# Second cross-attention: POOL makes the masked copies of q, and TensorE turns the next inputs between lowered scores and values

**Profiler page.** The page is one execution under the profiler, slowest core; times in us unless marked ns, Lnnn a source line. Parts: engine busy times, 40 slices in busy tenths (PEclk is TensorE's granted clock), DMA queues, the critical chain, the costliest instruction groups (busy, mean ns, idle before and its releaser), DMA issues. The chain is left out here.

```text
span 1421.4 us, 38198 instructions
## 1 busy us (share of the span) xinstructions
PE 1297.0 (91%) x14582; PEld 904.0 (64%) x14582; DVE 1060.6 (75%) x2617; ACT 943.5 (66%) x2499; POOL 689.1 (48%) x848
## 2 busy tenths in 40 slices
PE   4999999689999998897999999979979988889999
PEld 3666666357777776464677777755656666657776
DVE  4799998588888886674888888857647767676655
ACT  2556666489888887335888888853357777765433
POOL 4455555398888886115788888832210211100000
PEclk9999999999999999898999999989989999999999
DMA  8200000000000000000000000002110000000000
GB/s 222 84 3 3 3 3 3 2 1 5 5 6 5 5 5 5 4 1 0 1 6 5 5 5 5 5 5 63 30 31 3 3 2 3 3 2 9 16 15 23
DMA packets 36421, 21.56 MB, mean 15 GB/s; under 512 B 13149, under 2 KB 35218, under 8 KB 35986
## 3 DMA queue, kind: packets, MB, share of 16 engines
q1 hardware_dynamic: 36242, 19.13, 5.2%
HBM read 12.85 MB, written 2.10 MB: 11 GB/s over the span
## 5 line engine op out<-in xcount | busy, mean ns | idle before, releaser
L1185 ACT ACTIVATE w_prob_l<-w_score_bank_l,w_bias_l,w_inv_norm_l 128x128 f32<-128x128 f32 x512 | 226.1, 471 | 5.6 <-DVE w_bias_l L1047 5.5
L1114 POOL TENSOR_TENSOR w_half_turn_l<-w_raw_l,w_rot_s_l 128x256 f32<-128x256 f32 x256 | 204.4, 828 | 39.6 <-ACT w_raw_l L1157 39.6
L1131 POOL TENSOR_TENSOR w_inv_norm_l<-w_clipped_l,minus_half 128x16 f32<-128x16 f32 x64 | 204.2, 3191 | 5.8 <-ACT w_prob_l L1185 0.6
L1043 DVE TENSOR_REDUCE w_negmax_l<-w_score_bank_l 128x8 f32<-128x1024 f32 x64 | 78.4, 1224 | 78.4 <-PE w_score_bank_l L1280 78.4
L1237 PE MATMUL w_qk_bank_l<-w_qkv,w_hT_l 128*128 128x512 f32 x256 | 124.5, 610 | 11.1 <-DVE w_rot_l L1022 7.4
L323 DVE TENSOR_REDUCE n_negmax<-n_q_low 128x8 f32<-128x1024 f32 x64 | 78.3, 1224 | 68.8 <-PE n_q_low L770 68.8
L1185 ACT ACTIVATION_READ_ACCUMULATOR w_prob_l<-w_score_bank_l,w_bias_l,w_inv_norm_l 128x1 f32 x512 | 112.4, 220 | 0.0
L1708 DVE SCALAR_TENSOR_TENSOR x_all<-x_y,x_weight,x_all 128x128 f32<-128x128 f32 x256 | 72.0, 344 | 44.7 <-PE x_y L1818 44.4
L609 ACT ACTIVATE n_prob<-n_q_low 128x512 f32<-128x512 f32 x128 | 72.6, 594 | 42.1 <-PE n_q_bank L830 42.1
L1120 POOL TENSOR_TENSOR w_prob_l<-w_prob_l,w_inv_sum_l 128x512 f32<-128x512 f32 x64 | 66.5, 1040 | 67.7 <-DVE w_inv_sum_l L1054 67.7
L453 POOL TENSOR_SCALAR n_var_eps<-n_mv 128x8 f32<-128x8 f32 (+1 forms) x16 | 3.2, 200 | 197.0 <-DVE n_mv L307 167.9
(11 more groups left out here) (231 smaller groups left out, 3924.1 us busy)
## 6 DMA issues: line engine op xcount, KB each, us to landing
mask<-in_mask SPq DMA_DIRECT2D x4, 512.0 KB, 7.3
out<-x_all SPq DMA_DIRECT2D x8, 256.0 KB, 2.3
before<-z_all SPq DMA_DIRECT2D x16, 127.0 KB
x_all<-in_x SPq DMA_DIRECT2D x3, 512.0 KB, 7.8
ctx_all<-in_ctx SPq DMA_DIRECT2D x3, 512.0 KB, 7.0
w_qkv<-in_L_ffn_wqkv SPq DMA_DIRECT2D x2, 768.0 KB
e_w<-in_L_ffn_w SPq DMA_DIRECT2D x2, 512.0 KB
mask<-neg_mask SPq DMA_DIRECT2D x2, 512.0 KB, 5.4
```

The source lines that it names most:

```text
L1043: dve.tensor_reduce(negmax[u][:, :], score_bank[:, :].rearrange("p (h k) -> p h k", h=WH), AX.X, ALU.max, negate=True).then_inc(s["max_rea ...
L1114: last = pool.tensor_tensor(half(half_turn, t), half(raw, 1 - t), table, ALU.mult)
L1131: pool.tensor_tensor(inv_norm[u][:, :], clipped[u][:, :], g["minus_half"][:, 0:2 * WH], ALU.pow).then_inc(s["inv_norm_ready"], 1)
L1185: last = act.activation(prob[u][:, slot, :], score_bank[:, slot * P:(slot + 1) * P], ACT.Exp, scale=inv_norm[u][:, head:head + 1], bias=bi ...
```

**Timings so far.**

| what | before |
|---|---|
| time, median of 3 runs (lowest, highest) | 1424.69 us (1424.59, 1430.66) |
| the profiled execution's time, and its span | 1423.23 us, 1421.4 us |
| PE, DVE, ACT, POOL busy over the span | 1297.0, 1060.6, 943.5, 689.1 us |
| 1100 to 1140 us: PE, DVE, ACT, POOL busy of 40.00 us | 36.15, 27.81, 30.77, 9.71 us |
| 1180 to 1220 us: PE, DVE, ACT, POOL busy of 40.00 us | 35.52, 30.83, 30.40, 6.85 us |
| granted TensorE clock in both stretches | 1.00 |

**Task.**

```python
x = x + L0_xattn(_layernorm(x), ctx)
x = x + L0_ffn(_layernorm(x))            # two layers, local attention and a gated MLP
x = x + L1_xattn(_layernorm(x), ctx, ctx, mask, ...)
x = x + L1_ffn(_layernorm(x))            # 8 experts, top 2, and a shared one

def _L1_xattn_ref(query, key, value, mask, Wq, bq, Wk, bk, Wv, bv, Wo, bo):
    B, S, D, H = (2, 256, 128, 16)       # B and S follow the inputs: 32 and 128
    DK = D // H
    Q = _split_heads(query @ Wq.T + bq)
    K = _split_heads(key @ Wk.T + bk)
    V = _split_heads(value @ Wv.T + bv)
    scores = jnp.einsum('bhqd,bhkd->bhqk', Q, K) / math.sqrt(DK)
    scores = jnp.where(mask == 0, jnp.float32(-1000000000.0), scores)
    attn = jax.nn.softmax(scores, axis=-1)
    out = jnp.einsum('bhqk,bhkd->bhqd', attn, V)
    return out.transpose(0, 2, 1, 3).reshape(...) @ Wo.T + bo
```

**Patch.** In the second cross-attention ScalarE writes the scaled q once into `qk`, beside k, and POOL multiplies it with the head mask into the four copies `qm`, as it does in the first cross-attention. TensorE's order in a slot becomes scores, projections, outputs, lowered scores, inputs turned, values, turned z, turned shift. The waits that guarded `x_bank` ahead of the turned inputs move to the projection, and turned z and turned shift wait for the copy of the turned inputs. ScalarE takes the turned inputs after the first of its four exponentials, and the shift and turned z after the third.

```diff
-            q_gain, q_bias = sb("q_gain", [P, 4]), sb("q_bias", [P, 4])
+            q_bias = sb("q_bias", [P, 1])
...
 (POOL, slot)
                 else:
+                    if within(i - 1, NSEQ):
+                        lay_out_q(i - 1)
                     if within(i + 5, NSEQ):
                         sum_x(i + 5)
...
 (ACT, take_qk)
-                for v in range(4):
-                    act.activation(qm[u][:, v, :], x_bank[:, 0:P], ACT.Identity, scale=q_gain[:, v:v + 1],
-                                   bias=q_bias[:, v:v + 1])
+                act.activation(qk[u][:, 0, :], x_bank[:, 0:P], ACT.Identity, scale=float(ND) ** -0.5,
+                               bias=q_bias[:, 0:1])
                 act.activation(qk[u][:, 1, :], x_bank[:, P:2 * P], ACT.Identity,
-                               bias=g["cols2"][:, 1:2]).then_inc(s["q_ready"], 1)
+                               bias=g["cols2"][:, 1:2]).then_inc(s["rot_ready"], 1)
...
 (ACT, slot)
                     if within(i - 3, NSEQ):
                         exponential(i - 3, 0)
+                    if within(i, NSEQ):
+                        take_xT(i)
+                    if within(i - 3, NSEQ):
                         exponential(i - 3, 1)
+                        exponential(i - 3, 2)
                     if within(i - 2, NSEQ):
                         take_shiftT(i - 2)
                     if within(i - 12, NSEQ + 1):
                         take_output(i - 12)
                     if within(i - 3, NSEQ):
-                        exponential(i - 3, 2)
                         exponential(i - 3, 3)
-                    if within(i, NSEQ):
-                        take_xT(i)
...
 (PE, turn_inputs: these waits go, and project gets them where not first)
-                    wait(pe, "shiftT_ready", q - 2)
-                    if q >= 12:
-                        pe.wait_ge(expert["zT_ready"], q - 11)
-                        pe.wait_ge(expert["logits_ready"], q - 12)
...
 (PE, turn_output)
                 wait(pe, "v_ready", min(q + 11, NSEQ - 1))
+                wait(pe, "xT_ready", min(q + 12, NSEQ - 1))
...
 (PE, turn_shift)
                     wait(pe, "v_ready", min(q + 1, NSEQ - 1))
+                    wait(pe, "xT_ready", min(q + 2, NSEQ - 1))
...
 (PE, slot)
                         lowered_scores(i - 3)
+                    if within(i, NSEQ):
+                        turn_inputs(i)
                     if within(i - 4, NSEQ):
                         values(i - 4)
                     if within(i - 12, NSEQ + 1):
                         turn_output(i - 12)
                     if within(i - 2, NSEQ):
                         turn_shift(i - 2)
-                    if within(i, NSEQ):
-                        turn_inputs(i)
```

More of the change, by code:

```diff
@@ L265, in set_up @@
                 else:
-                    dve.tensor_scalar(q_gain[:, :], hmask, float(ND) ** -0.5, None, ALU.mult).then_inc(s["gains_ready"], 1)
+                    dve.tensor_scalar(q_bias[:, :], g["cols2"][:, 0:1], float(ND) ** -0.5, None, ALU.mult).then_inc(
+                        s["gains_ready"], 1)
                     dve.tensor_tensor(fixed[:, :], s_bank[:, 0:P], g["row_n2"][:, :],
@@ L269, in set_up @@
                 dve.wait_ge(s["setup_step"], 6 * part + 1)
[L270 to L273, removed]
                 dve.tensor_copy(term[0][:, :], fixed[:, :]).then_inc(s["setup_step"], 1)
@@ L516, in lay_out_q @@
                 wait(pool, "rot_ready", q)
-                if q == 0:
+                if q == 0 and first:
                     pool.wait_ge(g["tables_loaded"], g["tables_count"])
@@ L574, in take_qk @@
                 if q == 0:
-                    act.wait_ge(s["gains_ready"], 2)
+                    act.wait_ge(s["gains_ready"], 1)
                 wait(act, "v_psum", q)
                 wait(act, "shifted_ready", q - 3)
-                for v in range(4):
-                    act.activation(qm[u][:, v, :], x_bank[:, 0:P], ACT.Identity, scale=q_gain[:, v:v + 1],
-                                   bias=q_bias[:, v:v + 1])
+                act.activation(qk[u][:, 0, :], x_bank[:, 0:P], ACT.Identity, scale=float(ND) ** -0.5,
+                               bias=q_bias[:, 0:1])
                 act.activation(qk[u][:, 1, :], x_bank[:, P:2 * P], ACT.Identity,
-                               bias=g["cols2"][:, 1:2]).then_inc(s["q_ready"], 1)
+                               bias=g["cols2"][:, 1:2]).then_inc(s["rot_ready"], 1)
             def take_v(q):
@@ L731, in project @@
                     wait(pe, "v_ready", q - 1)
+                else:
+                    wait(pe, "shiftT_ready", q - 2)
+                    if q >= 12:
+                        pe.wait_ge(expert["zT_ready"], q - 11)
+                        pe.wait_ge(expert["logits_ready"], q - 12)
                 turns = ((0, 0, 0), (P, 1, P), (2 * P, 0, 3 * P), (3 * P, 1, 4 * P)) if first else ((0, 0, 0), (P, 1, P))
```

**Predicted.** The prediction took TensorE to bound the second cross-attention: 32 slots x 0.7 us of wait = 22 us, less 2 us for the end slots, gives 1424.7 - 20 = 1404.7 us; it forecast 1404.5 us, range 1399 to 1412.

**Effect.** The edit saved 1.3% of the run time.

| what | before | after |
|---|---|---|
| time, median of four runs each (lowest, highest) | 1425.23 us (1424.59, 1430.66) | 1406.65 us (1406.1, 1407.83) |
| ratio to before, 95% interval | | 0.9865 [0.9849, 0.9882] |
| the profiled execution's time, and its span | 1423.23, 1421.4 us | 1407.04, 1405.3 us |
| PE, DVE, ACT, POOL busy over the span | 1297.0, 1060.6, 943.5, 689.1 us | 1296.5, 1067.9, 906.4, 724.3 us |
| PE, DVE, ACT, POOL busy, 1100 to 1140 us | 36.15, 27.81, 30.77, 9.71 us | 40.00, 32.07, 26.55, 14.07 us |

The kernel is 1.35% faster. TensorE's work is the same (1297.0 and 1296.5 us), and so is its granted clock in the two stretches; the work is done with less waiting.

What follows compares the result with a forecast made beforehand.

Steps and rivals of the forecast that it cites:

- TensorE bounds the stage and its one large wait is ahead of the turned inputs: Second cross-attention: TensorE busy 36.15 of 40 us; its wait for ScalarE's copies out of x_bank, 0.7 us per slot, should go.
- The copy of the turned inputs hides under the values, the others under the scores: In each slot, 1.08 us of values cover ScalarE's copy of turned inputs; scores cover shift, turned z and logits.
- ScalarE writes q in one activation, not four, so v comes 3 x 0.457 = 1.4 us earlier: On ScalarE in each slot: one scaled q write replaces four, bringing the copy of v 1.4 us earlier.
- 32 slots x 0.7 us, less 2 us for the ends: Gain over the second cross-attention: 22 us from the removed wait, minus 2 us for first and last slots, so 20 us.
- VectorE has over a microsecond of idle time in each slot: In each slot, VectorE's idle time of over 1 us was claimed against a half-microsecond delay of its moments.
- POOL's sum of x is queued behind its copy and may hold VectorE's moments by half a microsecond: On POOL in each slot: the sum of x follows the 1.04 us multiplication, possibly delaying VectorE's moments half a microsecond.
- The rival, a loop through POOL that costs 0.9 us in each slot: POOL's copy and sum of x enter the loop from q through VectorE's moments: 32 x 0.2 us added, 1431 us.

**Why the prediction was right, and which step missed.**

The time fell by 18.6 us, to 1406.65 us, where a fall of 20 us, to 1404.5 us, was forecast. The main cause is the new order of TensorE's steps, with the order of ScalarE's copies that goes with it. A slot is the time from one sequence's row maximum to the next one's; early slots are those without turned z of the last block (sequences 2 to 10), late slots those with it. Before, TensorE wrote the turned shift, z and logits into a PSUM bank, and the very next thing it did was to write to that bank again, so it stood for 0.45 us in a steady early slot and for 0.73 to 0.78 us in a late one until ScalarE had copied them out. With the new order, 1.08 us of values hide the copy of the turned inputs and the next scores hide the others. With the order alone (ScalarE's four copies of q kept) the kernel took 1408.8 us (ratio to before 0.9875 [0.9852, 0.9897]); with POOL's copies alone it took 1426.6 us (0.9997 [0.9984, 1.0009]); with both, 1406.65 us (0.9865 [0.9849, 0.9882]). Each ratio is to runs of the kernel before on the same chip. TensorE's order and ScalarE's were not tried apart.

Point by point:

- "TensorE bounds the stage and its one large wait is ahead of the turned inputs": right. The wait is gone, TensorE is busy 40.00 us between 1100 and 1140 us (36.15 before), and the late slots went from 7.32 to 6.55 us, 0.77 each where 0.7 was forecast.
- "The copy of the turned inputs hides under the values, the others under the scores": right, no wait on TensorE stands there in steady slots. It held in another arrangement too: with the values moved between turned shift and turned inputs, the late slots were 6.54 us.
- "ScalarE writes q in one activation, not four, so v comes 3 x 0.457 = 1.4 us earlier": mis-sized, and not needed. The four activations overlapped and took 1.50 us together, the one takes 0.37 us, so v comes 1.1 us earlier. With the new order and ScalarE's four copies put back, v was copied by 1136.58 us and the turned inputs started at 1136.73 us, and the slots stayed at 6.55 us. The prediction named the copy as help and counted nothing for it, which the runs bear out but for about 1 us in the first two slots.
- "32 slots x 0.7 us, less 2 us for the ends": this term was sized on a mean that covers two kinds of slots. The early slots, without turned z, had a shorter wait: 6.0 us over 9 waits held one of 2.4 us, and the other eight are 0.45 us each; eight of them gained 0.5 us each, and the first two 2.4 us together. The 15 late slots gained 0.77 us each, and four slots nothing (next point). The errors nearly cancel, which is luck: the stage gained 18.65 us between its first and last row maximum, for 20 us forecast.
- "VectorE has over a microsecond of idle time in each slot": this step failed in four of the slots. There VectorE also runs the expert routing, TensorE waits up to 1.23 us for the row maximum, and the two pairs stayed at 14.99 us (14.93 before) where 13.1 us was to be had (twice 6.55). With the routing spread over five slots in place of three they took 13.09 us each. That is 3.8 us of the gain that the change did not get. The spreading made three other slots longer, so the stage got 3.0 us of it, and the whole time (1406.45 us) can't be told from the changed kernel's.
- "POOL's sum of x is queued behind its copy and may hold VectorE's moments by half a microsecond": no wait of VectorE for POOL is seen in the stage. But the sum, now right behind the copy, falls together with VectorE's cast of the shift, which takes 0.40 us for 0.17 in a steady slot. It costs no time here: with the order alone the cast took 0.17 us, and the slots were the same 6.25 and 6.55 us.
- The rival, a loop through POOL that costs 0.9 us in each slot: did not come about. POOL waits 5.1 us for ScalarE in most steady slots, and POOL's copies alone left the time at a ratio of 0.9997.

One thing stays open. With the same code ahead of the stage, the seven traces have the last group of matmuls of the layer before start at 1029.7, 1030.0, 1032.0, 1032.8, 1032.9, 1033.6 and 1036.6 us. The three kernels in which POOL has no copies here are the three earliest, but the times of whole runs do not follow that: POOL's copies alone had the same median as before. In the changed kernel's trace 2.85 of the 3.12 us are there by 292 us, long before the changed stage. What moves it was not tried.

**What to carry to other kernels.**

Where engines take turns on one PSUM bank, look at what the writer does next. Here its next write went to the same bank, and it stood 0.45 to 0.78 us in each slot for the reader's copies; 1.08 us of independent work between the two writes removed the wait in both orders that were tried, at no cost in work. Taking load off an engine that itself waits for the bottleneck gave nothing measurable (1.1 us less for ScalarE in each slot, ratio 0.9997). Size such a gain slot by slot, since slots with extra steps (here the routing on VectorE) have another bound that a shorter period uncovers.

**What the runs showed of the hardware.**

VectorE's small cast of the shift (128x16, SBUF to SBUF) takes 0.17 us alone. In the changed kernel it took 0.39 or 0.40 us in 20 of the stage's 32 sequences, and each time POOL's sum of x (128x128, 0.45 us) had started about 0.1 us before it. With ScalarE making the copies, as before, POOL's sum fell elsewhere and the cast took 0.17 us again. A steady slot of the changed kernel, POOL and VectorE, then the cast of the kernel before:

```profile
1142.64 0.45 POOL L493 TENSOR_TENSOR x_all<-x_all,z_all 128x128 f32<-128x128 f32 x1
1142.72 0.40 DVE L330 CAST n_shift<-n_negmax 128x16 bf16<-128x16 f32 x1
```

```profile
1143.11 0.17 DVE L333 CAST n_shift<-n_negmax 128x16 bf16<-128x16 f32 x1
```

The cast ends at 1143.12, 0.03 us after POOL's sum (1143.09). In the second slot of the stage POOL's longer copy of q holds the cast, and the sum holds the subtraction behind it. VectorE, then POOL, of the changed kernel:

```profile
1044.69 1.22 DVE L320 TENSOR_REDUCE n_negmax<-n_s_bank 128x8 f32<-128x1024 f32 x1
1046.01 0.86 DVE L330 CAST n_shift<-n_negmax 128x16 bf16<-128x16 f32 x1
1046.90 0.38 DVE L333 TENSOR_TENSOR n_shift<-n_negmax,n_shift 128x16 bf16<-128x16 f32 x1
```

```profile
1045.80 1.04 POOL L516 TENSOR_TENSOR n_qm<-n_qk,consts_f 128x512 f32<-128x512 f32 x1 [5.92 <-ACT n_qk L579]
1046.80 0.46 POOL L493 TENSOR_TENSOR x_all<-x_all,z_all 128x128 f32<-128x128 f32 x1
```

The cast ends at 1046.87, 0.03 us after POOL's copy (1046.84), and the subtraction at 1047.28, 0.02 us after POOL's sum (1047.26); the row maximum out of PSUM is 1.20 to 1.23 us with POOL at work or not. The Trainium skill, "SBUF — State Buffer", sections "SBUF: two separate sides" and "Who interferes with whom", says that VectorE's casts in a two-port mode, and its operations with two SBUF inputs when GpSimd's instruction reads SBUF, share a port pair with GpSimd, that whichever instruction starts first holds the pair for its whole length, and that `tensor_reduce` on trn2 never contends. The traces agree in the times: 0.86, 0.40 and 0.38 us for 0.17 where POOL's instruction started first, with ends 0.02 to 0.03 us behind POOL's in the rows shown, and the row maximum unchanged; in which mode the cast ran, they do not show. Here the cost fell into slack; a kernel bound by VectorE was not measured.
